# Feed-forward part of a transformer layer: another order of work on ScalarE, wider passes of the second norm on VectorE, the last norm on GpSimd

### Which function is being tuned?

```python
def act_quant_fake(x):
    scale = 127.0 / jnp.clip(jnp.max(jnp.abs(x), axis=-1, keepdims=True), EPS, None)
    return jnp.clip(jnp.round(x * scale), -128.0, 127.0) / scale
...
h = layernorm(x, ln1_w, ln1_b)
h = bitlinear(h, w1, b1)              # 1024 -> 4096, weights -1, 0 or 1
h = jax.nn.gelu(h, approximate=False)
h = layernorm(h, ln2_w, ln2_b)        # the second norm, over 4096
out = bitlinear(h, w2, b2)            # 4096 -> 1024
...
x = _layernorm(x + out)               # the last norm, over 1024
```

### What does the change do?

ScalarE takes the first two transposed groups of `t2` after the second gelu (before: after the third and its sum of squares), and does the third gelu, its squares and the fourth gelu before the third group; the fourth sum of squares follows that group. TensorE does both `t1` transposes ahead of the last group of `f2` (before: one ahead of it and one behind). VectorE does the three elementwise passes of the second norm in halves of 2048 columns (before: quarters of 1024), and the absolute maximum in one instruction over 4096 columns (before: four, and a fifth that joins them). The last subtract and multiply of the last norm go from VectorE to GpSimd, with the negated mean made there too; as `final` on VectorE then has one step less, each later step of `side` comes one place earlier.

```diff
@@ -420,6 +420,19 @@
                 if t + 3 < NTIL:
                     out_bias(t + 3)
 
+            def final(t):
+
+                k = n_rs
+                e.wait_ge(sem["ve_dve"], k + 1)
+                if t > 0:
+                    e.wait_ge(sem["ob_pool"], t)
+                e.tensor_scalar(col(NEG), col(MV + 2 * (k % 4)), -1.0, None, ALU.mult).then_inc(sem["pself"], 1)
+                power()
+                e.wait_ge(sem["pself"], t + 1)
+                e.wait_ge(sem["rs_pool"], k + 1)
+                e.tensor_scalar(xr[t % 3][:, :], xr[t % 3][:, :], col(NEG), col(RS + k % 8), ALU.add,
+                                ALU.mult).then_inc(sem["ob_pool"], 1)
+
             def with_b2(t):
                 if t == 0:
                     e.wait_ge(sem["d_b2"], 16)
@@ -436,13 +449,13 @@
             with_b2(0)
             for t in range(NTIL):
                 if t > 0:
-                    power()
+                    final(t - 1)
                 if t + 2 < NTIL:
                     power()
                 if t + 1 < NTIL:
                     power()
                     with_b2(t + 1)
-            power()
+            final(NTIL - 1)
 
 
         @blk.tensor
@@ -606,7 +619,7 @@
 
             def f2(t, k):
 
-                e.wait_ge(sem["te_act"], N_T2[t] + (k if k < 7 or t + 2 >= NTIL else 7) + 1)
+                e.wait_ge(sem["te_act"], N_T2[t] + k + 1)
                 if k == 0:
                     if t == 0:
                         e.wait_ge(sem["d_w2"], 64)
@@ -643,8 +656,9 @@
                     f2(t, k)
                     if k < 6:
                         t2(t, k + 2)
-                    elif t + 2 < NTIL:
-                        t1(t + 2, k - 6)
+                    elif k == 6 and t + 2 < NTIL:
+                        t1(t + 2, 0)
+                        t1(t + 2, 1)
 
 
         @blk.scalar
@@ -685,7 +699,11 @@
                 seg = gt[t % 2][:, i * 1024:(i + 1) * 1024]
                 e.activation(seg, hp[:, (i % 2) * 1024:(i % 2 + 1) * 1024], AF.Gelu, bias=0.0, scale=1.0,
                              accum_out=col(GS + gc)).then_inc(sem["g_act"], 1)
-                e.wait_ge(sem["g_act"], n + 1)
+
+            def square(t, i):
+                gc = (t % 2) * 4 + i
+                seg = gt[t % 2][:, i * 1024:(i + 1) * 1024]
+                e.wait_ge(sem["g_act"], 4 * t + i + 1)
                 e.activation(sqt[:, :], seg, AF.Square, bias=0.0, scale=1.0,
                              accum_out=col(GQ + gc)).then_inc(sem["sq_act"], 1)
 
@@ -695,19 +713,28 @@
                 if t == 0:
                     for i in range(4):
                         gelu(0, i)
+                        square(0, i)
             for t in range(NTIL):
-                if t + 1 < NTIL:
-                    for i in range(3):
+                more = t + 1 < NTIL
+                if more:
+                    for i in range(2):
                         gelu(t + 1, i)
+                        square(t + 1, i)
+
                 t2(t, 0)
                 t2(t, 1)
-                if t + 1 < NTIL:
+                if more:
+                    gelu(t + 1, 2)
+                    square(t + 1, 2)
                     gelu(t + 1, 3)
-                for k in range(8):
-                    if k < 6:
-                        t2(t, k + 2)
-                    elif t + 2 < NTIL:
-                        t1(t + 2, k - 6)
+                t2(t, 2)
+                if more:
+                    square(t + 1, 3)
+                for k in range(3, 8):
+                    t2(t, k)
+                if t + 2 < NTIL:
+                    t1(t + 2, 0)
+                    t1(t + 2, 1)
 
 
         @blk.vector
@@ -902,19 +929,17 @@
                 if t == 0:
                     e.wait_ge(sem["d_l2"], 32)
                 e.wait_ge(sem["rs_pool"], k + 1)
-                for i in range(4):
-                    seg = gt[b][:, i * 1024:(i + 1) * 1024]
+                for i in range(2):
+                    seg = gt[b][:, i * 2048:(i + 1) * 2048]
                     mine(e.tensor_scalar(seg, seg, col(G1 + 2), col(RS + k % 8), ALU.subtract, ALU.mult))
                     ready()
-                    mine(e.tensor_tensor(seg, seg, ln2w[:, i * 1024:(i + 1) * 1024], ALU.mult))
+                    mine(e.tensor_tensor(seg, seg, ln2w[:, i * 2048:(i + 1) * 2048], ALU.mult))
+                    ready()
+                    mine(e.tensor_tensor(seg, seg, ln2b[:, i * 2048:(i + 1) * 2048], ALU.add))
                     yield
-                    ready()
-                    mine(e.tensor_tensor(seg, seg, ln2b[:, i * 1024:(i + 1) * 1024], ALU.add))
-                    ready()
-                    mine(e.tensor_reduce(col(G1 + 5 + i), seg, AX.X, ALU.max, apply_absolute_value=True))
-                    yield
-                ready()
-                mine(e.tensor_reduce(col(G1 + 9), col(G1 + 5, 4), AX.X, ALU.max))
+                ready()
+                mine(e.tensor_reduce(col(G1 + 9), gt[b][:, :], AX.X, ALU.max, apply_absolute_value=True))
+                yield
                 ready()
                 mine(e.tensor_scalar(col(G1 + 9), col(G1 + 9), EPS, 1.0 / 127.0, ALU.max, ALU.mult))
                 ready()
@@ -944,11 +969,6 @@
                 e.wait_ge(sem["fo_dve"], t + 1)
                 r = xr[t % 3]
                 spread((r[:, 0:512], r[:, 512:1024]), kept)
-                yield
-                k = kept[-1]
-                e.wait_ge(sem["rs_pool"], k + 1)
-                e.tensor_scalar(r[:, :], r[:, :], col(MV + 2 * (k % 4)), col(RS + k % 8), ALU.subtract,
-                                ALU.mult).then_inc(sem["ob_dve"], 1)
                 yield
 
             kept = []

```

More of the change, by code:

```diff
@@ L262, in build_program @@
     BST, A1M, A1S, VE, RS, A1D, MV = 18, 30, 31, 32, 40, 48, 50
-    GS, GQ, G1, G2 = 64, 72, 80, 92
+    GS, GQ, G1, G2, NEG = 64, 72, 80, 92, 94
     def x1_ap(t, c0=0, c1=E):
@@ L280, in build_program @@
         "one_pool s_pe e_act m_dve m_pool av_pe nm_dve fl_pe fe_dve bg_dve dself xb_pool ve_dve rs_pool x1_dve "
-        "q1_dve t_pe te_act f1_pe b1_dve g_act sq_act q2_dve f2_pe fo_dve ob_dve x2_pool pself").split()
+        "q1_dve t_pe te_act f1_pe b1_dve g_act sq_act q2_dve f2_pe fo_dve ob_pool x2_pool pself").split()
     with contextlib.ExitStack() as stk:
@@ L338, in _ @@
             for t in range(NTIL):
-                e.wait_ge(sem["ob_dve"], t + 1)
+                e.wait_ge(sem["ob_pool"], t + 1)
                 e.dma_start(out_d[t * 128:(t + 1) * 128, :], xr[t % 3][:, :]).then_inc(sem[f"d_out{t % 3}"], 16)
```

### What did one profiled run look like?

One profiled execution on the slowest core, in us unless ns is written; L12 is line 12 of the kernel. 1 busy time (PEld: TensorE's weight loads), 2 busy tenths in 40 slices (PEclk: granted clock), 3 DMA queues, 4 the chain that ended last, 5 costly groups with the idle time before them and its releaser, 6 DMA issues.

```text
span 1509.4 us, 30329 instructions; the slowest of 8 cores (1496.8 to 1509.4 us)
## 1 busy us (share of the span) xinstructions
PE 1271.6 (84%) x9988; PEld 638.1 (42%) x9988; DVE 915.8 (61%) x1429; ACT 785.6 (52%) x1058; POOL 255.0 (17%) x351
## 2 busy tenths in 40 slices
PE   4899999999999979898388748498888888898896
PEld 1444555455544545455143313244444444344442
DVE  1322266575565645466044445788888888888874
ACT  0245678687787868688154503244334444444341
POOL 3111111312212122221123320011111111111100
PEclk9999999999999999899598878799999999999998
DMA  9901057566453434444911260000000000000000
GB/s 147 172 19 29 15 154 238 156 212 182 126 152 91 144 91 131 139 140 151 269 43 57 82 140 2 1 15 15 15 15 15 15 15 29 15 15 15 15 15 29
DMA packets 45936, 125.27 MB, mean 83 GB/s; under 512 B 4704, under 2 KB 21088, under 8 KB 44128
## 3 DMA queue, kind: packets, MB, share of 16 engines
q1 hardware_dynamic: 34272, 101.84, 21.7%
q0 software_dynamic: 11376, 19.40, 8.5%
q10 hardware_dynamic: 144, 2.10, 0.5%
HBM read 125.94 MB, written 16.78 MB: 95 GB/s over the span
## 4 chain that ended last, share of the span: by engine, by line
PE 56%; DVE 15%; ACT 10%; issue 8%; DMA 7%; POOL 3%; DVEq 0%; ACTq 0%; POOLq 0%; SPq 0%
PE psA L619 14%; PE pf L469 10%; PE psS L521 8%; PE pf L479 8%; ACT ptb L659 7%; PE psA L542 6%; PE psS L602 6%; DVE hp L882 4%; DMA xr<-xq 3%; DMA wo_s<-wo 3%; DVE q L929 2%; PE pf L504 2%; PE pf L584 1%; DMA wv_s<-wv 1%; ACT gt L686 1%
## 5 line engine op out<-in xcount | busy, mean ns | idle before, releaser
L659 ACT ACTIVATE ptb<-psS 128x1024 bf16<-128x1024 f32 (+7 forms) x640 | 546.7, 876 | 271.8 <-PE psS L521 256.6
L619 PE MATMUL psA<-w2s,q2T 128*128 128x512 fp8e4 x1024 | 252.5, 391 | 47.1 <-ACT q2T L671 47.1
L542 PEld LDWEIGHTS psA<-vv,ptb 128*128 128x128 bf16 x4352 | 215.7, 99 | 175.8 <-issue 68.7
L542 PE MATMUL psA<-vv,ptb 128*128 128x65 bf16 x4352 | 242.6, 195 | 33.3 <-DVE ptb L825 16.7
L469 PE MATMUL pf<-xT,wkq_s 128*128 128x512 bf16 x768 | 240.4, 394 | 34.0 <-DMA xT<-xt 16.9
L602 PE MATMUL psS<-w1s,q1T 128*128 128x512 fp8e4 x1024 | 231.7, 385 | 15.9 <-ACT q1T L671 15.9
L521 PE MATMUL psS<-qT,kT 64*128 64x512 bf16 (+7 forms) x1280 | 230.1, 355 | 13.5 <-ACT ptb L659 10.0
L372 POOL TENSOR_TENSOR ptb<-ptb,dmaskb 128x128 bf16<-128x128 bf16 x224 | 127.8, 574 | 564.1 <-ACT ptb L659 561.3
L686 ACT ACTIVATE gt<-hp 128x1024 bf16<-128x1024 f32 x64 | 67.7, 1058 | 188.7 <-DVE hp L882 188.6
L619 PEld LDWEIGHTS psA<-w2s,q2T 128*128 128x128 bf16 x1024 | 96.7, 100 | 152.3 <-issue 65.7
L602 PEld LDWEIGHTS psS<-w1s,q1T 128*128 128x128 bf16 x1024 | 99.8, 99 | 136.3 <-issue 25.9
(11 more groups left out here) (84 smaller groups left out, 1022.2 us busy)
## 6 DMA issues: line engine op xcount, KB each, us to landing
stage<-w1t SPq DMA_DIRECT2D x64, 512.0 KB, 4.7
stage<-w2t SPq DMA_DIRECT2D x64, 512.0 KB, 4.9
xT<-xt POOLq DMA_DIRECT2D x8, 1024.0 KB, 40.0
wspill<-tern SPq DMA_DIRECT2D x64, 128.0 KB, 2.0
xr<-xq SPq DMA_DIRECT2D x16, 512.0 KB, 3.8
out<-xr SPq DMA_DIRECT2D x16, 512.0 KB, 2.6
wkq_s<-wkq POOLq DMA_DIRECT2D x8, 512.0 KB, 6.7
w1s<-wspill SPq DMA_DIRECT2D x4, 1024.0 KB, 16.3
```

Of the source, the lines that this page charges most:

```text
L542: i = e.matmul(psA[:, h * 512 + c * 65:h * 512 + (c + 1) * 65], ptb[:, po:po + 128], vv[:, vo + 65 * h:vo + 65 * (h + 1)], start=(kb == 0 ...
L619: r = e.matmul(psA[:, nn * 512:(nn + 1) * 512], q2T[:, cc * 128:(cc + 1) * 128], w2s[:, cc * E + nn * 512:cc * E + (nn + 1) * 512], start= ...
L659: e.activation(bass.AP(ptb, (g % 3) * 1024 + noff(g), [[3 * 1024, 128], [512, 2], [1, w]]), bass.AP(psS[g % 2], noff(g), [[1024, 128], [51 ...
```

### How long did it take before?

| what | value |
|---|---|
| median of 3 runs | 1509.15 us |
| profiled execution, its own time | 1511.17 us |
| its span, slowest core (core 5) | 1509.4 us |
| 1050 to 1450 us: TensorE busy | 350.08 of 400.00 us, mean granted clock 0.98 |
| same stretch: VectorE busy | 341.42 us |
| same stretch: ScalarE busy | 164.35 us |
| same stretch: GpSimd busy | 42.77 us |
| `output` (L940) of two tiles that follow each other | starts at 1200.51 and 1235.90 us |

### Faster or slower?

The kernel now needs 2.9% less time.

The changed kernel takes 1464.3 us (median of 4 runs, 1462.03 to 1466.45) against 1507.66 us for the kernel before in the same comparison: ratio 0.971, 95% interval 0.9695 to 0.9725, 43.4 us less. The medians hold all executions of a kernel, the ratios leave out the slow ones, in which a die ran at a lower granted clock (here one of 1573.11 us of the kernel before).

What follows compares the result with a forecast made beforehand. VectorE was taken to bound the tile: 4.1 us saved, mostly returned by waits, leaving 1.4 to 1.5 us over 16 tiles, about 23 us, less 1.5 us at the end: 1487 us, between 1467 and 1503 us.

Steps and rivals of the forecast that it cites:

- last norm's pass and its root wait: VectorE, last norm: its pass and wait for the root leave VectorE, saving about 1.5 us a tile.
- second norm, first pass to `output`: VectorE, second norm: fewer fixed costs and gaps, one maximum of about 4.4 us for four of 1220 ns, saving 2.6 us.
- wait for the first norm's root: VectorE, first norm: GpSimd's added work delays the root, so VectorE waits 1.2 us, 0.4 more than before.
- new wait for the squares: VectorE, after the fourth sums: squares take about 4.6 us, VectorE has 2.4 us of other work, so waits 2.2 us.
- VectorE sets the tile of the kernel before: Feed-forward part: VectorE sets the 35.4 us tile, hardly waiting except 0.80 us for each reciprocal root from GpSimd.
- TensorE's stop of 2.98 us: TensorE, feed-forward part: its wait for a transposed group behind the third gelu is caught up before output, so not the limit.
- The price of the wide passes: VectorE, second norm: wider passes and one maximum, with the joining reduce gone, save 2.6 us together.
- the forecast's pass of about 2 us on GpSimd: GpSimd, ahead of the first norm's root: negated mean, a root and a 1024-column pass, about 2 us by its 2142 ns add.
- TensorE's own cycle just below VectorE's: TensorE, each tile: its cycle of about 33.3 us stays just below the 33.9 us VectorE and ScalarE need.
- one tile's 1.5 us: Start of the feed-forward part: counted as one of 16 tiles, each saving 1.4 to 1.5 us.
- 1.5 us for the pass on the slower engine: End of the kernel: the last tile's pass runs on the slower GpSimd, taking 1.5 us off the gain.

### Why the direction was right and the size wrong

**The main cause.** VectorE's chain of a tile became shorter, and TensorE's loop (from `f1` by `sums`, gelu and the transposes back to `f1`), which would have stopped about half of the gain, became shorter with it. The wide passes with one maximum are the larger part: put back to quarters they take the changed kernel from a ratio of 0.971 to 0.9942 against the kernel before, some 35 us of the 43. But alone they bring 22.6 us (1483.79 against 1506.38 us), because VectorE then waits for TensorE's `f1` 22.5 us in 350 us; the new order of ScalarE and TensorE alone brings nothing (1508.91 against 1509.63 us); the changed kernel with the old order put back brings only some 21 us (1488.88 against 1509.63 us); wide passes and order together, with the last norm still on VectorE, bring 39.4 us (1470.24 against 1509.63 us). The gain of the two exceeds the sum of the parts by about 16 us. Which part of the new order shortens TensorE's loop, ScalarE's sequence or the earlier `t1` transposes, no run shows.

**The sum of a tile, as the traces show it:**

| VectorE, per tile | forecast | measured |
|---|---|---|
| last norm's pass and its root wait | -1.5 us | -1.5 us |
| second norm, first pass to `output` | -2.6 us | -2.65 us |
| wait for the first norm's root | +0.4 us | -0.8 us |
| new wait for the squares | +2.2 us | +1.83 us |
| sum | -1.5 us | -3.1 us |
| tile | 33.9 us | 32.19 us shortest, 32.63 us mean |

**The forecast that VectorE sets the tile of the kernel before, and that TensorE's stop of 2.98 us costs nothing: right.** With that stop moved and nothing else changed the tile stayed at 35.33 us.

**The price of the wide passes: right.** From the first pass of the second norm to `output`, 14.68 us became 12.03 us. One reduce over 4096 columns takes 4420 ns where four over 1024 took 4 x 1220 = 4880 ns; an estimate from the two, t = a + b x columns, gives a fixed cost of 153 ns and 1.04 ns a column. The Trainium skill, VectorE: DVE Perf Modes, section The TRN2 errata, gives (N + 151)/0.96 ns for an fp32 add of N columns; by that formula 4096 and 1024 columns take 4424 and 1224 ns, so the bf16 reduces of this case fit it too.

**The step that failed: the forecast's pass of about 2 us on GpSimd, and behind it VectorE's wait of 1.2 us for the first norm's root.** The price was taken from GpSimd's add of 2142 ns, which reads two tensors; the pass reads one tensor and two columns of scalars and took 1193 ns. The root then ends as VectorE comes free, so the wait is none: 1.2 us a tile less than forecast, some 18 us over 15 tiles, the largest part of the 22.7 us by which the forecast was too high. With 1.2 us less in each tile the forecast's own sum gives 2.7 us a tile and about 1467 us (an estimate). What else was off nearly cancels inside a tile: the wait for the squares is 0.4 us shorter than forecast, and TensorE's loop, taken to bound nothing, adds 0.44 us. The rest of the difference is at the start, below.

With the pass done twice, so that this stretch of GpSimd's work takes about what was forecast, the wait was 1.28 us and the kernel took 1489.39 us, against 1464.3 us with the pass once. That this lies close to the forecast of 1487 us is partly chance, as the wait for the squares was 1.83 us there and TensorE's loop made up for it.

The Trainium skill, GPSIMD Engine Reference, section Elementwise, gives about 2.6 cycles an element for an add of two tensors, as the floor set by two read streams that take turns at one read port, and 1.03 to about 1.8 cycles for tight loop bodies. At the 1.2 GHz of that section the two durations measured here come to 2.5 and 1.4 cycles an element (an estimate), in line with it.

**The wait for the squares: right in kind, forecast 0.4 us too long.** The fourth `sums` does come later in VectorE's order, and VectorE waits 1.83 us, not 2.2: from the start of that `sums` to the first step that needs the squares there are 4.15 us, where the forecast had 4.6. It goes away when the last norm's pass and its wait return to VectorE; with only that undone the kernel took 1470.24 us. That is why the move to GpSimd, which takes 2.3 us a tile of passes and waits from VectorE, is worth only 5 to 6 us in all: of each tile's 2.3 us, 1.8 come back as this wait.

**TensorE's own cycle just below VectorE's: too rough.** The forecast let it bound nothing. In the changed kernel it bounds some tiles: of the 12 tiles in the mean of 32.63 us five took 32.76 to 33.19 us, and in each of these VectorE waits for `f1`, while the shortest took 32.19 us. Ahead of such a tile stands a slow group of `f2`, the first line here (core 5); the other lines are the long tile's start:

```profile
1027.01 2.31 PE L632 MATMUL psA<-w2s,q2T 128*128 128x512 fp8e4 x8 [2.18 <-ACT q2T L685]
...
1041.68 1.28 DVE L965 SCALAR_TENSOR_TENSOR xr<-psA,absp,x1b 128x1024 f32<-128x1024 f32 x1
1044.10 1.28 DVE L909 SCALAR_TENSOR_TENSOR hp<-psS,st,b1r 128x1024 f32<-128x1024 f32 x1 [1.14 <-PE psS L615]
1045.30 1.67 DVE L954 TENSOR_SCALAR q<-gt,absp 128x1024 f16<-128x1024 bf16 x4
1047.56 1.28 DVE L909 SCALAR_TENSOR_TENSOR hp<-psS,st,b1r 128x1024 f32<-128x1024 f32 x1 [0.58 <-PE psS L615]
```

The group of `f2` behind TensorE's stop took 2.31 to 3.45 us in 6 of 12 tiles of this trace and 1.89 us in the other 6. After each of the six slow groups VectorE waited for `f1` in the tile that begins at the next `output`, and after none of the other six. A slow group cost TensorE up to 1.6 us more, and the tile with the wait was 0.6 to 1.0 us longer than the shortest. Of the mean of 0.44 us above the shortest tile, four fifths lie in the five tiles with such a wait; the rest, mostly two tiles of about 32.6 us without one, is not explained. At the start the forecast had counted one tile's 1.5 us, and 6.1 us came: the first two second norms, which both stand ahead of the first `output`, bring 5.3 us of them by 2.65 us each (an estimate). At the end the time from the last `output` grew by 0.8 us, where the forecast had 1.5 us for the pass on the slower engine.

### What carries over to other kernels?

Before an engine's saving is multiplied by the number of tiles, work out the next loop as well: follow one buffer from an engine back to itself, through every wait, and set its length beside the engine that seems to bound. Where the two lie within a few per cent (here 35.3 us, and 34.06 us once VectorE waits for the other loop), a change to the shorter loop is worth nothing alone, a change to the longer one only until the other stops it, and both together more than their sum. Price an operation on another engine by a row with as many tensor inputs as it has, and see which later instruction of that engine somebody waits for.

### What did the runs show of the hardware?

GpSimd: a pass of 128x1024 f32 with one tensor input and two scalar columns took 1193 ns, an add of two tensors of 128x1024 took 2142 ns, a 128x1 multiply by a constant 231 ns, a 128x1 power 549 ns (medians).

VectorE beside GpSimd: four bf16 to f16 passes of 1024 columns took 2.65 us together when the first began during GpSimd's add, and 1.67 us when the add had ended first (from 1045.30 us in the long tile above, where the add ran from 1043.11 to 1045.25 us), so a late `sums` wins about 1 us back. The first pass alone pays: in the tile of 1205.61 us it ran 1.46 us, from 1208.00 to 1209.46, and the add beside it ended at 1209.18; the other three took 0.47 us each. The Trainium skill, GPSIMD Engine Reference, section Specifications, names contention of GpSimd with VectorE instructions in a two-port mode or with two inputs in SBUF; these rows give a price of it here, and which mode the passes run in they do not show. The passes of `sums`, which read PSUM, kept their 1.28 us beside GpSimd's add.

TensorE's clock: in the 4 us up to the end of the stop of 2.23 us the granted clock was 0.99, with TensorE busy for 1.88 of 4.00 us; in the stretch of the eight matmuls behind the stop it was 0.51, the lower of the two levels (1.2 GHz); and in the next 9.4 us it was 1.00, the upper one (2.4 GHz). These are windows of core 5; after the times: busy us and instructions of PE, PEld, DVE, ACT and POOL, clock, DMA share, GB/s:

```profile
1219.00:1223.00 4.00, 1.88 (x12) 0.88 (x10) 3.07 (x6) 1.82 (x6) 0.00 (x0) 0.99 0.01 2
...
1222.90:1226.40 3.50, 3.28 (x8) 1.16 (x9) 1.28 (x7) 1.60 (x4) 0.55 (x1) 0.51 0.00 0
...
1226.60:1236.00 9.40, 9.40 (x63) 4.92 (x61) 8.87 (x7) 3.47 (x6) 0.00 (x0) 1.00 0.00 0
```

In the changed kernel the six stops of 2.18 to 2.24 us all had a slow group behind them, the five stops of 1.4 us none; with GpSimd's pass done twice all 11 stops, of 2.77 to 3.53 us, had one. But the length of the stop does not decide alone: behind one stop of 2.54 us in the changed kernel the group took 1.89 us, and in the kernel before a stop of 2.98 us stood ahead of a group of 3.18 us in one tile and of 1.89 us in another:

```profile
1214.54 3.18 PE L619 MATMUL psA<-w2s,q2T 128*128 128x512 fp8e4 x8 [2.98 <-ACT q2T L671]
...
1285.14 1.89 PE L619 MATMUL psA<-w2s,q2T 128*128 128x512 fp8e4 x8 [2.98 <-ACT q2T L671]
```
